# A recommendation tower: shuffle behind the next transposes, z weight parts and merged scales at other places, last flat products in one run

### What is the reference?

```python
y = layer_norm(jnp.einsum('bnd,ed->bne', sparse_t, Ws), gs, bs)
y = jnp.einsum('bne,pn->bep', y, Wsi)
y = layer_norm(y, gsi, bsi)
T = jnp.concatenate([x[:, None, :], jnp.swapaxes(y, 1, 2)], axis=1)
Z = jnp.einsum('bnd,bmd->bnm', T, T)
Zflat = Z[:, TRIL_I, TRIL_J]
out = layer_norm(Zflat @ Wl.T, gl, bl)      # first 384 columns kept
...
h = jnp.concatenate([z, r_dense_t], axis=1)
h = jnp.maximum(h @ W_top1 + b_top1, 0.0)
h = jnp.maximum(h @ W_top2 + b_top2, 0.0)
y = h @ W_top3
```

### What does the change do?

On TensorE the shuffle of unit i-1 comes after the transposes of unit i+2. Part 0 of the z weights stands behind the transposes of step -1, parts 1 and 2 stand ahead of the contraction in step 0, and part 3 ahead of it in step 1. In the last step parts 0 and 1 of top2 of tile 2 move behind the flat products of tile 3, and the transposes of tile 3's normalised rows stand ahead of top1_dense. On VectorE merged_scales runs in step -1 instead of step 0. The arithmetic is the same.

```diff
--- before.py
+++ after.py
@@ -563,13 +563,17 @@
                     expand(i)
                 if 0 <= i - 1 < NU:
                     gram(i - 1)
+                if i == 0:
+                    zx_weights(1)
+                    zx_weights(2)
+                if i == 1:
+                    zx_weights(3)
                 if 0 <= i + 1 < NU:
                     contract(i + 1)
                 if i == -1:
                     x_sums()
                     expand_bias(0)
                     expand(0)
-                    zx_weights(0)
                 if 0 <= t and k == 1:
                     flat_linear(t, 2)
                 if 0 < t and k == 2:
@@ -577,12 +581,12 @@
                     top2(t - 1, 3)
                 if 0 <= t and k == 3:
                     top1(t, 0)
+                if 0 <= i + 2 < NU:
+                    transposes(i + 2)
+                if i == -1:
+                    zx_weights(0)
                 if 0 <= i - 1 < NU:
                     shuffle(i - 1)
-                if 0 <= i + 2 < NU:
-                    transposes(i + 2)
-                if -1 <= i <= 1:
-                    zx_weights(i + 2)
                 if 0 <= t and k == 1:
                     flat_linear(t, 3)
                 if 0 <= t and k == 2:
@@ -598,7 +602,7 @@
                 if 0 <= t and k == 0:
                     flat_linear(t, 0)
                     flat_linear(t, 1)
-                if 0 < t and k == 0:
+                if 0 < t < NT - 1 and k == 0:
                     top2(t - 1, 0)
                     top2(t - 1, 1)
                 if 0 <= t and k == 1:
@@ -611,10 +615,12 @@
             flat_linear(NT - 1, 2)
             flat_linear(NT - 1, 3)
             flat_linear(NT - 1, 4)
+            top2(NT - 2, 0)
+            top2(NT - 2, 1)
             top2(NT - 2, 2)
             top2(NT - 2, 3)
+            z_transposes(NT - 1)
             top1_dense()
-            z_transposes(NT - 1)
             top3(NT - 2)
             top1(NT - 1, 0)
             top1(NT - 1, 1)
@@ -1099,7 +1105,6 @@
                     z_weights()
                 if i == -1:
                     merge_mask()
-                if i == 0:
                     merged_scales()
                 if i == 3:
                     merge_weights()
```

### Where does the old version spend its time?

The page is one execution under the profiler, slowest core; times in us unless marked ns, Lnnn a source line. Parts: engine busy times, 40 slices in busy tenths (PEclk is TensorE's granted clock), DMA queues, the critical chain, the costliest instruction groups (busy, mean ns, idle before and its releaser), DMA issues.

```text
span 187.3 us, 5301 instructions
## 1 busy us (share of the span) xinstructions
PE 152.9 (82%) x2211; PEld 103.7 (55%) x2211; DVE 114.8 (61%) x269; ACT 68.2 (36%) x184; POOL 105.8 (56%) x112
## 2 busy tenths in 40 slices
PE   0498997594795968489978989999998999879884
PEld 0374623443453565345566855667677667565573
DVE  1778844628536447964688784678877468860320
ACT  3006641202326284124353352534426235421121
POOL 6877877777777787877777777777840000000000
PEclk9999999879589589969999999999999999999999
DMA  6946674653444111111111111111110000000000
GB/s 178 330 126 193 210 194 112 144 156 83 120 132 139 26 28 26 27 25 28 32 27 28 32 28 25 32 24 30 31 21 3 0 3 3 0 5 3 0 0 0
DMA packets 6965, 12.21 MB, mean 65 GB/s; under 512 B 2445, under 2 KB 2701, under 8 KB 6718
## 3 DMA queue, kind: packets, MB, share of 16 engines
q1 hardware_dynamic: 3470, 8.41, 14.9%
q0 software_dynamic: 3328, 3.41, 9.2%
q10 hardware_dynamic: 144, 0.05, 0.1%
HBM read 11.87 MB, written 0.00 MB: 63 GB/s over the span
## 4 chain that ended last, share of the span: by engine, by line
PE 59%; DVE 22%; ACT 7%; issue 7%; DMA 3%; SPq 1%; ACTq 0%; DVEq 0%
PE pq L347 9%; PE po L434 8%; PE ph L547 5%; DVE vary L851 5%; PE pq L338 5%; PE pw L367 4%; PE pg L421 4%; PE pv L389 4%; PE ph L480 3%; PE ph L468 3%; DMA dts<-denset 3%; DVE prod L831 3%; DVE var L835 3%; ACT embt L637 2%; PE po L508 2%
## 5 line engine op out<-in xcount | busy, mean ns | idle before, releaser
L320 POOL DMA_INDIRECT emb<-table,idx x104 | 102.5, 986 | 32.2 <-issue 31.2
L851 DVE TENSOR_REDUCE vary<-sq 128x16 f32<-128x512 f32 x32 | 20.4, 678 | 14.2 <-ACT sq L654 11.8
L367 PE MATMUL pw<-sel,emb 128*128 128x192 f32 (+4 forms) x128 | 21.9, 314 | 5.2 <-DVE emb L843 4.7
L831 DVE TENSOR_TENSOR prod<-pq,emb 128x384 f32<-128x384 f32 (+1 forms) x16 | 9.5, 591 | 24.1 <-PE pq L347 24.0
L367 PEld LDWEIGHTS pw<-sel,emb 128*128 128x128 f32 x128 | 19.1, 191 | 6.9 <-DVE emb L843 5.2
L654 ACT ACTIVATE sq<-pv 128x512 f32<-128x512 f32 x32 | 17.3, 591 | 13.6 <-PE pv L389 13.6
L861 DVE TENSOR_TENSOR tt<-pv,invy 128x512 f32<-128x512 f32 x32 | 20.6, 686 | 0.6
L347 PEld LDWEIGHTS pq<-g,embt 128*128 128x128 f32 x104 | 14.9, 213 | 10.6 <-ACT embt L637 8.1
L347 PE MATMUL pq<-g,embt 128*128 128x128 f32 x104 | 17.0, 308 | 4.4 <-ACT embt L637 4.4
L406 PEld LDWEIGHTS pg<-tt 128*32 128x32 f32 x1024 | 11.7, 112 | 12.7 <-issue 12.1
L642 ACT ACTIVATE std<-var,a_sb 128x6 f32<-128x6 f32 (+1 forms) x16 | 4.8, 300 | 37.9 <-DVE var L835 37.9
(11 more groups left out here) (138 smaller groups left out, 203.0 us busy)
## 6 DMA issues: line engine op xcount, KB each, us to landing
wl<-wlt SPq DMA_DIRECT2D x8, 256.0 KB, 2.8
emb<-table,idx POOLq DMA_INDIRECT x104, 3.1
mw<-wlt SPq DMA_DIRECT2D x4, 256.0 KB, 3.4
wb<-wlt SPq DMA_DIRECT2D x3, 256.0 KB, 3.5
w1s<-w SPq DMA_DIRECT2D x3, 256.0 KB
b_sb<-pack_b SPq DMA_DIRECT2D x1, 648.5 KB, 7.4
dts<-denset SPq DMA_DIRECT2D x1, 512.0 KB, 6.1
w1s<-w SPq DMA_DIRECT2D x1, 512.0 KB, 7.9
```

The source lines that it names most:

```text
L320: pool.indirect_dma_start(emb[:, k, :], None, table, bass.IndirectOffsetOnAxis(ap=idx[:, k:k + 1], axis=0)).then_inc(gathered[u], 16)
L367: mm = pe.matmul(pw[(t * UPT + mm_) % 2][:, (lo - UR * mm_) * PR:(hi - UR * mm_) * PR], lhs, sel[:, c, lo - b0:hi - b0, :].rearrange("p j ...
L851: dve.tensor_reduce(vary[u % 2][:, s * UR:(s + 1) * UR], sq[:, s, :].rearrange("p (b q) -> p b q", q=PR), AX.X, ALU.add).then_inc(vary_rea ...
```

### What were the times without the change?

| | |
|---|---|
| time, median of 3 runs | 190.42 us (188.53 to 191.7) |
| profiled execution, its own time | 189.11 us |
| its span | 187.3 us |
| TensorE matmul busy | 152.9 us, 82% |
| VectorE busy | 114.8 us, 61% |
| ScalarE busy | 68.2 us, 36% |
| GpSimd busy | 105.8 us, 56% |
| TensorE's share of the chain that ended last | 59% |
| VectorE's share of that chain | 22% |

### What was predicted before the run?

After the setup, a loop in which TensorE's order matters was taken to bound the kernel. 5 + 3.1 + 3.5 - 0.6 = 11 us, capped by the gathers to 8 off 190.4: 182.4 us, range 178 to 187.

### What happened to the run time?

Change in run time: -6.6%.

The changed kernel took 177.75 us (median of 4, 176.5 to 179.24) against 190.67 us of the kernel before: a ratio of 0.934, 95% interval 0.922 to 0.945, so 12.9 us less by the medians. It is faster. The profiled execution after took 178.01 us, span 176.2 us, against 189.11 and 187.3.

The account below looks back on a forecast made before the run.

Parts of the forecast that it names:

- The transposes ahead of the shuffle: TensorE's loop: transposes fill the masked copy wait, the shuffle the transposes' copy wait; 0.4 us a unit, 5 us over about twelve.
- merged_scales off the path: Setup: moved to step -1 while TensorE is busy, it leaves the chain from scaled rows to row sums; 3.1 us.
- The z weight parts in two waits: Setup: parts 1 and 2 fill contract's 3.5 us wait, part 3 the longest masked copy wait; 3 to 4 us.
- The gathers as a cap: Last gather lands near 141, last transposes begin near 152, setup slack 4 to 9 us; 11 us gain cut to 8.
- No gain at the end: Last step: the last statistics' square root stays behind the ReLU at 175.89, which needs all flat products and top2 parts.
- 0.6 us lost by top1_dense: Last step: top1_dense, now behind the last transposes, costs about 0.6 us.
- The strongest other way: Row sums and square roots close each loop, gathers hold early units; only merged_scales' 3.1 us less 0.6 remains: 188 us.

### Why was the prediction right in its direction and short in its size?

The forecast was 182.4 us, 8 us less than before, in a range of 178 to 187; the kernel took 177.75, 12.9 us less and a quarter of a us below the range.

**Main cause.** In all these traces TensorE and VectorE run their instructions in the order of the program, and in the changed kernel less work stands behind a wait that it does not need: the transposes run ahead of the shuffle, parts of the z weights fill two waits, and merged_scales no longer delays the masked copy. By its waits, in one profiled execution each, the changed kernel idles 6.5 us less for the masked copy (12.2 to 5.7), 3.5 less for the scaled rows (4.7 to 1.2) and 1.2 less for the copy of the transposes (4.4 to 3.2), but 4.4 more for a gather and 1.2 more for the normalised rows. With fewer and shorter waits the clock fell less: the same 2211 matmuls were busy for 148.2 us instead of 152.9. Span times mean granted clock estimates the span at full clock: 177.7 us in the median of 14 executions of the kernel before, 170.8 in the median of four of the changed one. So of the 11.9 us between the median spans (187.85 and 175.95) 6.9 are order and about 5 are clock. (The 12.9 us of the result rest on four other executions of the kernel before.) Moved alone, the shuffle gave 182.3 us and the setup (z weight parts and merged_scales) 183.5 us, against 189.7; every execution of either was faster than each of the seven of the kernel before that ran beside them.

**The clock was no term of the sum: the step that failed.** The prediction counted each wait at its length and nothing for what follows it. The kernel before had a granted clock of 0.945 in the median of 14 executions, never above 0.963; the changed one had 0.971 in all four. The clock's share is (1 - 0.945) x 187.85 = 10.3 us before and (1 - 0.971) x 175.95 = 5.1 us after. These 5 us are about what the forecast was short of (4.7 us). They were to be read in the trace before: part 3 of the z weights took 3.62 us, right behind the 3.39 us idle stretch that merged_scales caused, where part 0 had taken 1.99 us at 26.7.

**That the forecast's 8 us lie near the 6.9 us at full clock is partly luck.** Its terms were too large and its allowance for the gathers made up for it: 5, 3.1 and 3.5 us, 11.6 in all, measured 3.2, 1.4 and 3.0, 7.6 in all, each moved alone and at full clock.

**The transposes ahead of the shuffle, said to give 0.4 us a unit, 5 us in all.** The mechanism held, with a smaller size at full clock: moved alone it brought units 8 to 15 from 55.6 to 53.8 us, 0.26 us a unit, and 3.2 us at full clock over the whole kernel. Together with the clock that it kept up, the kernel with this part alone took 182.3 us against 189.7, more than the 5 us. It also has a cost that the prediction did not name: at unit 4 the shuffle now stands behind the wait for the gathers and ran 3.4 us after its masked copy, and the setup without the moved shuffle reached that unit's products 1.9 us earlier (53.6 against 55.5).

**merged_scales off the path, 3.1 us** (its two times, 43.07 and 46.29, are 3.2 us apart). The wait went as said: with this move alone the 3.39 us idle stretch was gone. What it is worth at the end stays open. By the medians the kernel took 185.2 us against 189.6, 4.4 less, but the interval of its ratio, 0.972 to 1.003, holds no change at all, and at full clock it gave 1.4 us. That estimate may be low: 1.5 us of the old wait (46.3 to 47.8) lay in a stretch at the lower level, where the product counts waiting at half of its length.

**The z weight parts in two waits, 3 to 4 us.** This held: alone 3.0 us at full clock, 4.5 by the medians (185.1 against 189.6), and the wait for the scaled rows went from 4.7 to 1.5 us.

**The gathers as a cap, 3 us off the sum.** Right in place: the new 4.4 us wait is for the eight gathers of unit 4, at 51.8 us. The size came near too: with direct transfers in place of the gathers the changed kernel took 174.9 us against 177.75, so they cost it about 2.9, part of which may be clock. The kernel before was the same without its gathers (189.5 against 189.7).

**No gain at the end and 0.6 us lost by top1_dense.** No gain held: from the last masked copy (168.27 before, 156.96 after) to the start of the ReLU of tile 2 (175.89, 164.58) both kernels take 7.62 us: joining the flat products moved nothing. By the order of the program that is because ScalarE takes the last square root behind that ReLU, and the ReLU needs all of top2. The moved top1_dense cost a little. In the changed kernel's chain of waits it (L457) stands ahead of the first top1 product:

```profile
166.35 0.55 PE po L446 x3
166.90 0.22 PE pq L457 x2
...
168.32 0.87 PE pq L468 x6
```

From the transposes (L446) to top1 (L468) it is 1.97 us here, and 1.68 before (177.67 to 179.35): 0.3 us and not 0.6, since top1_dense hides mostly behind VectorE's scaling. That this edit alone costs 0.3 us was not tried; it is read from the traces.

**The strongest other way, 188 us.** It said that row sums and square roots close each loop, so that the order on TensorE gives nothing. The shuffle moved alone (181.1 to 184.1 us) refutes it.

### What carries over to other kernels?

On an in-order queue, ask of each wait what stands behind it that does not need it, and after a reorder ask it again of what moved: here the shuffle went behind a wait for gathers. An idle stretch of TensorE is dearer than its length when a stretch at the lower clock follows it; read both together, and compare variants also by span times mean clock before adding their gains, or the clock is counted twice. The products of one kernel's executions lay 1.6 to 5 us apart here, so small differences between medians of four are not firm. Where a chain of small transfers runs beside the loop, compare landing and use for each unit: the smallest lead, here at the first unit of the second tile, is where the gain ends.

### What did the runs show of the hardware?

Fourteen executions of one kernel varied by 8.6 us (184.7 to 193.3 us of span), and the granted clock accounts for almost all of it: times the mean clock they lie within 2 us (176.1 to 178.1). Nothing in the program differs between them. With direct transfers the changed kernel did not follow this: its four products lie 5 us apart (166.7 to 171.7).

An indirect gather of 128 rows keeps GpSimd busy for 0.94 us and the next starts 0.30 us later; issue to landing is 2.9 us in the median, 5.5 at the most. The Trainium skill, "Perfetto Trace Analysis", DMA Instruction — SWDGE (GPSIMD), says that the interval in the profile ends when the descriptors are written and not when the data has moved; the two numbers of this trace agree. So the pace of the gathers here is that of GpSimd's issue, about 1.25 us each, whatever their landing takes, and one direct transfer for a whole unit, of rows in the table's order, did away with the wait.
